# Last mixture of a two-layer kernel: four of its eight experts on 320 gathered slots each

## Chip, core and metric

The kernel runs on one core of one Trainium2 chip. The metric is the time of the program on the device in microseconds (us), median over runs. TensorE multiplies matrices (PE in the profile, PEld for its weight loads), VectorE is DVE, ScalarE is ACT, GpSimd is POOL, and SyncE (SP) issues DMAs.

## The reference, cut to what matters

1024 tokens of width 128 pass through cross attention, a mixture of 64 experts, a second cross attention, and a last mixture of 8 experts. Only the last mixture is changed:

```python
capacity = max(1, int(T * 1.25 / E))            # T = 1024, E = 8: 160
probs_full = softmax(xt @ Wr)
topv, topi = top_k(probs_full, 2)               # two experts for each token
topv = topv / sum(topv)
onehot = one_hot(topi, E)
rank = cumsum(onehot, axis=0)                   # per expert and per place k
keep = (rank <= capacity) * onehot
w = einsum('tk,tke->te', topv, keep)            # weight of each token and expert
h = gelu(einsum('td,edf->etf', xt, W1) + b1)    # f = 512
y = einsum('etf,efd->etd', h, W2) + b2
out = einsum('te,etd->td', w, y)
```

The rank counts first and second choices apart, so an expert has at most 2 x 160 = 320 weights that are not zero.

## The kernel before

Every engine runs one program written out by hand; semaphores tie them together, and each engine does its list strictly in order. The last mixture is computed for all tokens and all experts, with a weight of zero where a token is not routed. Its work is 64 tiles: for each of the 16 entries (expert, half of the tokens) of `QS`, four tiles of 128 hidden features by 512 tokens.

For a tile, PE makes the hidden product in three matmuls (`ffn_hidden`: operands are split into a high and a low part, so high x high, high x low, low x high), ACT applies Gelu twice to the PSUM bank (L747 writes the rounded high part `acth`, L751 the full value `act`), DVE subtracts them to get the low part `actl` (L1657), and PE adds three more matmuls into the output bank of that entry (`ffn_out`), two tiles later. Once in four tiles PE spreads the weights of one entry over the partitions (`weight_rows`, the `selw` matmul), and DVE copies that (L1669), multiplies it with the output (`weighted`, L1588) and adds it to the running sum (`summed`, L1602). `rows_at` sets the tile at which this is done.

POOL splits each expert's two weight matrices into high and low parts (`split_weights`, L546 a rounding copy and L547 a subtraction, two of each per expert) as the weights come in. Two experts' parts fit in `splits`, so an expert's split waits for the matmuls of the expert two before. SP loads the weights into a ring of three (`expert_weights`).

The first tiles lie beside the end of the second attention. A common slot counter `s` orders all engines; tile `n` has slot `LAG + 64 + n`. At fixed slots (`STATISTICS`, `NORMALISE`, `ROUTER_RANKS`, `ROUTER_WEIGHTS` and so on, one number for each half of the tokens) lie the layer norm of the attention's result, the router and its ranks. `router_weights` (L1563 to L1577, on DVE) turns ranks into weights for one half, PE transposes them (L1150), ACT copies them to `wT` (L717), and only then does the first hidden product start. POOL makes the reciprocal roots of the layer norm (`power`, L457). In the first mixture, rows of tokens are gathered from DRAM by indirect DMAs that POOL issues (L501), 32 of 128 rows each. At the end PE transposes the sum, and DVE adds it to `x` (`layer_sum`, L1673), in three pieces that SP stores.

## Time and profile before

| | |
|---|---|
| median of 3 runs | 362.95 us (362.40 to 363.37) |
| profiled execution | 363.82 us, of which the span is 361.9 us |
| granted clock of TensorE over the span | 0.926 |
| PE / DVE / ACT / POOL busy | 306.4 / 247.7 / 192.0 / 127.1 us |
| last mixture, first hidden product to the end | 248.9 to 361.9 us |

The span is the time from the first to the last instruction. Busy time is a union over instructions, and matmuls overlap in the array, so a matmul's own duration is longer than its share of the time.

### The profile page before, as it was taken

The numbers are of one execution on the slowest core, as the hardware profiler recorded it, in microseconds if no ns is written. First come the engines' busy times: TensorE is split into PE (matmuls) and PEld (weight loads), VectorE is DVE, ScalarE is ACT, GpSimd is POOL, SyncE is SP. The second block draws the span as 40 slices with busy tenths as digits, with TensorE's granted clock in tenths as the row PEclk, the third lists the DMA queues.
The fourth block names the chain that finished last, engine by engine and source line by source line (L and its number), as shares of the span: only waits on it lengthen the run. The fifth ranks groups of instructions, "written<-read, shape, count | busy, mean of one in ns | idle before, by whom it ended". The sixth has DMA issues, their size and how long they took to land.

```text
span 361.9 us, 6232 instructions
## 1 busy us (share of the span) xinstructions
PE 306.4 (85%) x2260; PEld 209.4 (58%) x2260; DVE 247.7 (68%) x574; ACT 192.0 (53%) x351; POOL 127.1 (35%) x146
## 2 busy tenths in 40 slices
PE   2996939668888888984579999999898999999995
PEld 1575424357767677872115455545565777777773
DVE  2776895525575554458497778664779888998876
ACT  1463212132344224443135767776886888888881
POOL 5682455644214429153224401110103633253100
PEclk9997677969999999999556999999999999999998
DMA  6962392356563553400604300030000211000001
GB/s 217 274 244 88 82 179 29 26 38 143 135 129 56 133 135 21 164 12 23 140 1 103 62 5 2 3 120 1 0 2 0 69 49 58 3 0 0 2 1 58
DMA packets 12633, 25.37 MB, mean 70 GB/s; under 512 B 2051, under 2 KB 5403, under 8 KB 12347
## 3 DMA queue, kind: packets, MB, share of 16 engines
q1 hardware_dynamic: 11323, 22.22, 21.8%
q0 software_dynamic: 1024, 2.10, 6.8%
q10 hardware_dynamic: 256, 0.66, 0.6%
q8 instruction: 18, 0.29, 0.3%
q14 instruction: 12, 0.10, 0.1%
HBM read 20.94 MB, written 3.93 MB: 69 GB/s over the span
## 4 chain that ended last, share of the span: by engine, by line
PE 64%; DVE 16%; ACT 7%; DMA 5%; issue 4%; POOL 3%; SPq 0%; DVEq 0%; POOLq 0%; ACTq 0%
PE bank L757 55%; PE bank L966 3%; DVE score L1611 2%; PE bank L954 2%; DMA x<-in_x 2%; DVE xn L1278 1%; DMA big<-q_parts 1%; DMA xg<-normalised,slot_token 1%; POOL rstd L457 1%; DVE st L1265 1%; PE bank L904 1%; PE bank L786 1%; POOL big L511 1%; DVE pbuf L1409 1%; POOL xg L501 1%
## 5 line engine op out<-in xcount | busy, mean ns | idle before, releaser
L757 PE MATMUL bank<-frbuf,splits 128*128 128x512 f32 x384 | 95.8, 399 | 1.3 <-DVE frbuf L1657 1.0
L757 PEld LDWEIGHTS bank<-frbuf,splits 128*128 128x128 f32 x384 | 69.7, 188 | 21.5 <-issue 5.3
L1657 DVE TENSOR_TENSOR frbuf<-pbuf,frbuf 128x512 fp32r<-128x512 f32 x64 | 52.4, 829 | 12.0 <-ACT pbuf L751 11.5
L501 POOL DMA_INDIRECT xg<-normalised,slot_token x32 | 34.2, 1068 | 51.9 <-DVE slot_token L1429 44.6
L1611 DVE TENSOR_REDUCE score<-bank 128x2 f32<-128x512 f32 x64 | 42.2, 687 | 14.4 <-PE bank L757 13.6
L747 ACT ACTIVATE frbuf<-bank,biases 128x512 fp32r<-128x512 f32 x64 | 44.2, 691 | 13.2 <-PE bank L757 9.8
L723 ACT ACTIVATE pbuf<-bank 128x512 f32<-128x512 f32 x64 | 37.1, 598 | 15.9 <-PE bank L757 15.6
L751 ACT ACTIVATE pbuf<-bank,biases 128x512 f32<-128x512 f32 x64 | 43.8, 684 | 0.0
L1435 DVE CAST splits<-bank 128x1024 fp32r<-128x1024 bf16 x16 | 19.6, 1224 | 31.8 <-PE bank L757 21.6
L757 PE MATMUL bank<-ks,big 128*128 128x256 bf16 x128 | 29.6, 323 | 6.4 <-DVE score L1611 3.7
L757 PE MATMUL bank<-splits,frbuf 128*128 128x512 f32 (+1 forms) x144 | 32.0, 373 | 0.8 <-ACT frbuf L668 0.8
L546 POOL CAST splits<-ew 128x512 fp32r<-128x512 f32 x16 | 13.1, 818 | 45.8 <-PE bank L757 45.8
L640 ACT COPY ctxT<-bank 128x512 f32<-128x512 f32 x8 | 4.7, 586 | 46.0 <-PE bank L904 46.0
L757 PEld LDWEIGHTS bank<-splits,frbuf 128*128 128x128 f32 x144 | 24.5, 188 | 5.2 <-ACT splits L646 1.0
L757 PE MATMUL bank<-big,ks 128*128 128x256 bf16 x128 | 25.3, 285 | 0.4 <-ACT pbuf L723 0.4
L757 PEld LDWEIGHTS bank<-ks,big 128*128 128x128 bf16 x128 | 10.0, 106 | 25.1 <-DVE score L1611 13.7
L457 POOL TENSOR_TENSOR rstd<-veps,mhalf 128x4 f32<-128x4 f32 (+1 forms) x10 | 9.4, 940 | 38.8 <-DVE veps L1270 36.5
L547 POOL TENSOR_TENSOR splits<-ew,splits 128x512 fp32r<-128x512 f32 x16 | 21.9, 1370 | 1.3
L646 ACT CAST splits<-bank 128x1024 fp32r<-128x1024 bf16 x16 | 16.2, 1011 | 8.2 <-PE bank L954 8.2
L757 PE MATMUL bank<-pbuf,vaug 128*9 128x256 f32 x256 | 19.7, 381 | 0.0
L531 POOL CAST nmp<-score 128x16 bf16<-128x16 f32 x8 | 1.6, 196 | 44.4 <-DVE score L1611 44.4
L757 PE MATMUL bank<-xnT,packa 128*88 128x512 f32 (+2 forms) x28 | 16.2, 706 | 1.1 <-ACT xnT L590 1.0
(194 smaller groups left out, 495.7 us busy)
## 6 DMA issues: line engine op xcount, KB each, us to landing
big<-in_w SPq DMA_DIRECT2D x8, 704.0 KB
ew<-in_ew SPq DMA_DIRECT2D x16, 256.0 KB, 3.2
big<-in_w SPq DMA_DIRECT2D x8, 352.0 KB
ks<-k_parts SPq DMA_DIRECT2D x4, 512.0 KB, 8.8
k_parts<-parts SPq DMA_DIRECT2D x2, 768.0 KB, 4.8
big<-q_parts SPq DMA_DIRECT2D x8, 192.0 KB
x<-in_x SPq DMA_DIRECT2D x1, 512.0 KB, 5.5
k_parts<-parts SPq DMA_DIRECT2D x1, 512.0 KB, 2.8
```

The source lines that it names most:

```text
L457: pool.tensor_tensor(out=rstd[:, cs], in0=veps[:, cs], in1=mhalf[:, 0:n], op=ALU.pow).then_inc(ln_rstd, 1)
L501: pool.indirect_dma_start(out=xg[:, g % 2, j, :], out_offset=None, in_=xn_dram, in_offset=bass.IndirectOffsetOnAxis(ap=slot_token[:, g % 3 ...
L546: chained(pool.tensor_copy(high[:, e % 2, :], ew[:, e % RING1, i, :]))
L547: pool.tensor_tensor(out=low[:, e % 2, :], in0=ew[:, e % RING1, i, :], in1=high[:, e % 2, :].bitcast(F32), op=ALU.subtract).then_inc(split, 1)
L646: a.copy(PTs[:, j, :], bank[4][:, :].bitcast(BF16)).then_inc(e_PTa, 1)
L723: a.activation(prob1[:, e % NPROB, :], bank[2 + e % 2][:, :], ACT.Exp).then_inc(a_exp, 1)
L747: a.activation(acth[:, n % NA, :], bank[n % 3][:, :], ACT.Gelu, bias=bias).then_inc(f_hi, 1)
L751: a.activation(act[:, n % 4, :], bank[n % 3][:, :], ACT.Gelu, bias=bias).then_inc(f_act, 1)
L757: return pe.matmul(out_, lhsT, rhs, start=start, stop=stop, skip_group_check=True)
L1435: v.tensor_copy(PTs[:, j, :], bank[3][:, :].bitcast(BF16)).then_inc(e_PTv, 1)
L1611: v.tensor_reduce(nm1[:, c, 2 * hp:2 * hp + 2], bank[m % 2][:, :].rearrange("p (h k) -> p h k", h=2), X, ALU.max, negate=True).then_inc(a_ ...
L1657: v.tensor_tensor(out=actl[:, n % NA, :], in0=act[:, n % 4, :], in1=acth[:, n % NA, :].bitcast(F32), op=ALU.subtract).then_inc(f_lo, 1)
```

## The change

Experts 0, 1, 2 and 7 stay as they are. Experts 3, 4, 5 and 6 (`SPARSE`) are computed on 320 slots each, two for each of the 160 places of a first or second choice. The order is the three first experts on either half, then the four on slots, then expert 7: 12 entries and 48 tiles, of which 16 are 320 columns wide and 32 are 512 wide.

For each half of the tokens DVE works out, ahead of the weights, the slot of each of a token's two choices (`didx`; a row that has none gets a number out of bounds) and puts both weights into four columns behind the token's normalised row, beside the row's numbers. POOL scatters those rows, 132 floats long, to DRAM: 16 indirect DMAs of 128 rows, half of them between the two `power` steps. The table in DRAM, and that for returned rows, is filled with zeros and out-of-bounds numbers during the first mixture by two DMAs of SP (0.68 and 1.05 MB). SP waits for all scatters, loads the rows of the four experts in 12 DMAs, and then loads the weights of experts 6 and 7. PE transposes an expert's rows, DVE makes high and low parts (`xsT`), and the tile work follows on 320 columns. An expert's output gets its bias, is transposed back, scaled by the weight column and scattered by POOL, three indirect DMAs for each expert, to a table with one row for each token and choice. At the end SP and ACT load that table, and DVE (first half) and POOL (second half) add its two rows to `x`.

`splits` and the ring hold three experts now. To make room, buffers of the first mixture share memory with others (`rk` in `packc`, `xg` in the third weight buffer, `sil`, `gv`, `gT` in `parts`), and the third weight load waits for the last gathered rows.

```diff
-QS = [(0, 0), (1, 0), (0, 1), (1, 1)] + [(e, h2) for e in range(2, 8) for h2 in range(2)]
+XT_AT, Y_AT, YT_AT, YS_AT = -2, 5, 6, 6
+SPARSE = (3, 4, 5, 6)
+DENSE_FIRST = [(e, h2) for h2 in range(2) for e in range(S0)]
+DENSE_LAST = [(e, h2) for e in range(S0 + NS, E1) for h2 in range(2)]
+QS = DENSE_FIRST + [(e, None) for e in SPARSE] + DENSE_LAST
...
+        def returned_rows(queue, h2):
+            for j in range(2):
+                queue.wait_ge(y_out[j], 48 * NS // 2)
+            for k in range(2):
+                at = k * T + h2 * T // 2
+                queue.dma_start(ysum[:, k, 4 * h2:4 * h2 + 4, :], y_dram[at:at + T // 2].rearrange(
+                    "(c p) d -> p c d", p=P)).then_inc(ys_in[h2], 16)
...
+                if g == RING0:
+                    sp.wait_ge(z_row, 2)
+                    sp.dma_start(disp_dram.rearrange("(p r) w -> p r w", p=P),
+                                 view(zrow, (0, NS * ROWS1 // P), (1, XW))).then_inc(z_out, 16)
+                    sp.dma_start(y_dram.rearrange("(p r) d -> p r d", p=P),
+                                 view(zrow, (0, 2 * T // P), (1, P))).then_inc(z_out, 16)
...
-            for e in range(RING1, E1):
+            for e in range(RING1, 2 * RING1):
                 sp.wait_ge(f_w2, e - RING1 + 1)
                 expert_weights(e)
+            sp.wait_ge(d_rows, 16 * 2 * NC)
+            for j in range(NS):
+                dispatched_rows(j)
+            for e in range(2 * RING1, E1):
+                sp.wait_ge(f_w2, e - RING1 + 1)
+                expert_weights(e)
+            returned_rows(sp, 0)
...
+            def dispatch_rows(h2):
+                pool.wait_ge(r_slot, 2 * h2 + 2)
+                pool.wait_ge(z_out, 32)
+                for c in range(4 * h2, 4 * h2 + 4):
+                    for k in range(2):
+                        pool.indirect_dma_start(
+                            out=disp_dram, in_=xn[:, c, :], in_offset=None,
+                            out_offset=bass.IndirectOffsetOnAxis(ap=didx[:, c, k:k + 1], axis=0),
+                            bounds_check=NS * ROWS1 - 1, oob_is_err=False).then_inc(d_rows, 16)
...
             power(8)
+            dispatch_rows(0)
             power(9)
-            for e in range(2, E1):
+            dispatch_rows(1)
+            for e in range(RING1, E1):
                 for i in range(2):
                     split_weights(e, i)
+                if e >= 2 * RING1:
+                    return_rows(e - 2 * RING1)
+            for j in range(E1 - 2 * RING1, NS):
+                return_rows(j)
+            pool.wait_ge(x3_sb, NC)
+            pool.wait_ge(ys_in[1], 32)
+            chained(pool.tensor_tensor(out=x[:, 4:8, :], in0=x[:, 4:8, :], in1=ysum[:, 0, 4:8, :],
+                                       op=ALU.add))
+            pool.tensor_tensor(out=x[:, 4:8, :], in0=x[:, 4:8, :], in1=ysum[:, 1, 4:8, :],
+                               op=ALU.add).then_inc(x4_y, 1)
...
+            def dispatched_operands(j):
+                v.wait_ge(xs_ps, j + 1)
+                if j >= 1:
+                    v.wait_ge(f_H, NF * (Q0 + j))
+                chained(v.tensor_copy(xsT[:, 0, :], bank[7][:, 0:ROWS1]))
+                v.tensor_tensor(out=xsT[:, 1, :], in0=bank[7][:, 0:ROWS1],
+                                in1=xsT[:, 0, :].bitcast(F32), op=ALU.subtract
+                                ).then_inc(xs_sb, 1)
...
+            def returned_weighted(j):
+                v.wait_ge(xs_k, 2 * j + 2)
+                v.wait_ge(y_ps, j + 1)
+                if j >= 2:
+                    v.wait_ge(y_out[j % 2], 48 * (j // 2))
+                for a, n in enumerate((P, P, REST1)):
+                    ins = v.tensor_scalar(yrow[0:n, j % 2, a, :], bank[5 + j % 2][0:n, chunk(a)],
+                                          xs[0:n, j, a, P + a % 2:P + a % 2 + 1], None, ALU.mult)
+                ins.then_inc(y_sc, 1)
...
+            def returned_sum():
+                xh = x[:, 0:4, :]
+                v.wait_ge(ys_in[0], 32)
+                chained(v.tensor_tensor(out=xh, in0=xh, in1=ysum[:, 0, 0:4, :], op=ALU.add))
+                chained(v.tensor_tensor(out=xh, in0=xh, in1=ysum[:, 1, 0:4, :], op=ALU.add))
...
             for at in (0, TB):
-                weighted(2 * E1 - 1, at, TB)
-            layer_sum(0)
+                weighted(NQ - 1, at, TB)
             for at in (0, TB):
-                summed(2 * E1 - 1, at, TB)
-            layer_sum(1)
-            layer_sum(2)
+                summed(NQ - 1, at, TB)
+            returned_sum()
+            for i in range(len(LAST_CHUNKS)):
+                layer_sum(i)
```

Line numbers of the changed kernel differ: PE's matmuls are L891 there (L757 before), the tile's subtraction L1883 (L1657).

DVE in `router_weights`, either half, before: from ranks (`sres<-bank,roh`) to the three parts of the weights (`wparts`).

```order
L1563 SCALAR_TENSOR_TENSOR sres<-bank,roh 128x64
L1568 TENSOR_TENSOR sres<-sres,rtv 128x64
L1571 TENSOR_TENSOR sres<-sres 128x32
L1573 CAST wparts<-sres 128x4x8
L1574 TENSOR_TENSOR sres<-sres,wparts 128x32
L1576 CAST wparts<-sres 128x4x8
L1577 TENSOR_TENSOR wparts<-sres,wparts 128x4x8
```

The same place now (`didx` holds the slots, `xn` the rows to be sent):

```order
L1736 SCALAR_TENSOR_TENSOR sres<-bank,roh 128x64
L1741 TENSOR_TENSOR sres<-bank,soff 128x32
L1745 TENSOR_TENSOR sres<-sres 128x32
L1747 TENSOR_REDUCE sres<-sres 128x8
L1748 TENSOR_SCALAR didx<-sres 128x8
L1750 COPY xn<-rtv 128x4x2
L1751 TENSOR_TENSOR sres<-sres,rtv 128x64
L1754 TENSOR_TENSOR sres<-sres 128x32
L1756 CAST wparts<-sres 128x4x8
L1757 TENSOR_TENSOR sres<-sres,wparts 128x32
L1759 CAST wparts<-sres 128x4x8
L1760 TENSOR_TENSOR wparts<-sres,wparts 128x4x8
```

Five instructions stand between the ranks and the weights that were not there.

POOL from the second layer norm on, now (before: both `power` rows in one, then the splits of experts 2 to 7 without a break):

```order
L546 TENSOR_TENSOR rstd<-veps,mhalf 128x4
L654 DMA dispatched<-xn,didx 1280x132 x8
L546 TENSOR_TENSOR rstd<-veps,mhalf 128x4
L654 DMA dispatched<-xn,didx 1280x132 x8
L644 CAST splits<-ew 128x512
L645 TENSOR_TENSOR splits<-ew,splits 128x512
...
L665 DMA returned<-ctxT,big 2048x128 x3
L644 CAST splits<-ew 128x512
L645 TENSOR_TENSOR splits<-ew,splits 128x512
...
L665 DMA returned<-ctxT,big 2048x128 x9
L689 TENSOR_TENSOR x<-x,ks 128x512
L691 TENSOR_TENSOR x<-x,ks 128x512
```

The 28 scatters and two sums share POOL's list with the splits of experts 3 to 7; the splits of experts 0 to 2 lie in the attention.

PE where the first gathered expert begins, now (`xsT` are its 320 columns, L1357 its transposes):

```order
L891 MATMUL bank<-frbuf,splits 128x512 x6
L1357 MATMUL bank<-ident,big 128x128 x2
L1357 MATMUL bank<-ident,big 128x64
L891 MATMUL bank<-frbuf,splits 128x512 x9
L891 MATMUL bank<-xsT,splits 128x320 x3
L891 MATMUL bank<-frbuf,splits 128x512 x3
L891 MATMUL bank<-xsT,splits 128x320 x3
L891 MATMUL bank<-biased,selw 128x512
```

The transposes stand two tiles ahead of the first hidden product on slots, behind the hidden product of tile 22.

## Rows read from the trace of the kernel before

**Rows 1.** Page, first line: the span.

```profile
span 361.9 us, 6232 instructions
```

**Rows 2.** Chain of work that ended last, in time: start, us, what.

```profile
260.13 1.43 POOL rstd L457
...
276.39 77.37 PE bank L757 x320
```

**Rows 3.** Timeline of PE, steady tiles: start, us, engine, line, out<-in, count.

```profile
296.05 0.38 PE L757 MATMUL bank<-biased,selw 24*128 24x512 bf16 x1
296.37 5.73 PE L757 MATMUL bank<-frbuf,splits 128*128 128x512 f32 x24
302.03 0.38 PE L757 MATMUL bank<-biased,selw 24*128 24x512 bf16 x1
```

**Rows 4.** Timeline of DVE: router weights of either half.

```profile
246.36 0.23 DVE L1568 TENSOR_TENSOR sres<-sres,rtv 128x64 f32<-128x64 f32 x1
...
247.51 0.19 DVE L1577 TENSOR_TENSOR wparts<-sres,wparts 128x32 bf16<-128x32 f32 x1
...
273.11 0.22 DVE L1563 SCALAR_TENSOR_TENSOR sres<-bank,roh 128x64 f32<-128x64 f32 x1
...
274.36 1.14 DVE L1574 TENSOR_TENSOR sres<-sres,wparts 128x32 f32<-128x32 f32 x1
```

**Rows 5.** Timeline of POOL at the second of these places.

```profile
274.14 1.31 POOL L547 TENSOR_TENSOR splits<-ew,splits 128x512 fp32r<-128x512 f32 x1
```

**Rows 6.** DMA issues: KB each, median us to landing.

```profile
normalised<-xn SPq DMA_DIRECT2D x2, 256.0 KB, 2.3
```

**Rows 7.** Timeline of SP, first mixture: weights of two groups.

```profile
80.46 0.36 SPq L334 DMA_DIRECT2D big<-in_w  x1
...
92.30 0.34 SPq L334 DMA_DIRECT2D big<-in_w  x1
```

**Rows 8.** Timeline of PE: eight matmuls of 256 columns.

```profile
160.91 1.20 PE L757 MATMUL bank<-splits,frbuf 128*128 128x256 f32 x8
```

**Rows 9.** Groups of ACT by shape, a Gelu: count, busy us, mean ns, idle before.

```profile
L747 ACT ACTIVATE frbuf<-bank,biases 128x512 fp32r<-128x512 f32 x64 | 44.2, 691 | 13.2 <-PE bank L757 9.8
```

**Rows 10.** Groups of DVE by shape, same columns.

```profile
L1657 DVE TENSOR_TENSOR frbuf<-pbuf,frbuf 128x512 fp32r<-128x512 f32 x64 | 52.4, 829 | 12.0 <-ACT pbuf L751 11.5
...
L1669 DVE COPY vbuf<-bank 128x512 f32<-128x512 f32 x16 | 10.9, 682 | 0.0
L1602 DVE TENSOR_TENSOR qkbuf<-qkbuf 128x512 f32<-128x512 f32 x13 | 8.8, 681 | 0.0
...
L1602 DVE TENSOR_TENSOR qkbuf<-qkbuf 128x256 f32<-128x256 f32 x2 | 0.8, 422 | 0.1
```

**Rows 11.** Groups of POOL by shape: the two halves of a split.

```profile
L547 POOL TENSOR_TENSOR splits<-ew,splits 128x512 fp32r<-128x512 f32 x16 | 21.9, 1370 | 1.3
L546 POOL CAST splits<-ew 128x512 fp32r<-128x512 f32 x16 | 13.1, 818 | 45.8 <-PE bank L757 45.8
```

**Rows 12.** The gathers: ns min/median/max of all 32 (tile view).

```profile
L501 POOL DMA_INDIRECT xg<-normalised,slot_token x32: 938/944/2742, 55.7 to 136.1; - x32
```

**Rows 13.** Timeline of POOL, first mixture: two gathers of one group.

```profile
64.34 2.74 POOL L501 DMA_INDIRECT xg<-normalised,slot_token  x1 [2.50 <-DVE slot_token L1429]
67.39 0.94 POOL L501 DMA_INDIRECT xg<-normalised,slot_token  x1 [0.30 <-issue]
```

**Rows 14.** Timeline of DVE at the start of that group.

```profile
63.98 2.29 DVE L1409 TENSOR_TENSOR ew<-rk,iota_s 128x4096 bf16<-128x4096 bf16 x1
```

**Rows 15.** Chain of work, first mixture: a gather up to its landing.

```profile
69.89 4.57 DMA xg<-normalised,slot_token
```

**Rows 16.** Timeline of DVE at the end: the last two pieces of the sum.

```profile
358.70 0.95 DVE L1673 TENSOR_TENSOR x<-x,bank 128x256 f32<-128x256 f32 x2
```

**Rows 17.** Two stretches: length, busy us of PE, PEld, DVE, ACT, POOL, granted clock.

```profile
168.00:171.00 3.00, 1.14 (x4) 0.50 (x4) 2.46 (x11) 1.18 (x3) 0.69 (x1) 1.00 0.23 66
171.00:174.00 3.00, 1.50 (x4) 0.79 (x4) 1.31 (x4) 0.78 (x2) 1.99 (x1) 0.63 0.72 151
```

More of the change, by code:

```diff
@@ L69, with dense_count, sparse_at, width @@
 TILE0 = NB * NH
-QS = [(0, 0), (1, 0), (0, 1), (1, 1)] + [(e, h2) for e in range(2, 8) for h2 in range(2)]
 def rows_at(q):
-    return min(4 * q + 5, 62)
+    return min(NF * q + 5, NT - 2)
+def dense_count(q):
+    return q if q < Q0 else q - NS
+XT_AT, Y_AT, YT_AT, YS_AT = -2, 5, 6, 6
+def sparse_at(j, step):
+    return NF * (Q0 + j) + step
+def width(q):
+    return P * NF if QS[q][1] is not None else ROWS1
 SCALE1 = 1.0 / float(HD) ** 0.5
-SLOTS = LAG + 64 + 64 + 2
 E1, F1 = 8, 512
@@ L1200, in weight_rows, with dispatched_transposes @@
                     pe.wait_ge(a_oun, 2 * NB)
                 else:
-                    pe.wait_ge(f_wbc, q - 1)
-                mm(bank[5 + q % 2][:, :], selw[:, e, :], wT[:, half(h2)]).then_inc(f_bc, 1)
+                    pe.wait_ge(f_wbc, dq - 1)
+                if q >= Q0:
+                    pe.wait_ge(y_sc, NS)
+                mm(bank[5 + dq % 2][:, :], selw[:, e, :], wT[:, half(h2)]).then_inc(f_bc, 1)
+            def dispatched_transposes(j):
+                pe.wait_ge(xs_in[j], 48)
+                if j == 0:
+                    pe.wait_ge(r_wT, 2)
+                else:
+                    pe.wait_ge(xs_sb, j)
+                for a, n in enumerate((P, P, REST1)):
+                    ins = pe.transpose(bank[7][:, a * P:a * P + n], xs[0:n, j, a, 0:P],
+                                       ident[0:n, 0:n])
+                ins.then_inc(xs_ps, 1)
@@ L1242, in _ @@
                             head_values(hg, kc)
-                for q in range(2 * E1):
-                    if n == rows_at(q):
+                for q in range(NQ):
+                    if n == rows_at(q) and QS[q][1] is not None:
                         weight_rows(q)
+                for j in range(NS):
+                    if n == sparse_at(j, XT_AT):
+                        dispatched_transposes(j)
                 if 2 <= n < NT + 2:
                     ffn_out(n - 2)
+                for j in range(NS):
+                    if n == sparse_at(j, YT_AT):
+                        returned_transposes(j)
             for i in range(len(LAST_CHUNKS)):
@@ L1651, in _ @@
                     continue
+                for j in range(NS):
+                    if n == sparse_at(j, Y_AT):
+                        returned(j)
                 v.wait_ge(f_act, n + 1)
@@ L1664, in _ @@
                         summed(q)
[L1665 to L1669 removed]
+                for j in range(NS):
+                    if n == sparse_at(j, XT_AT):
+                        dispatched_operands(j)
+                    if n == sparse_at(j, YS_AT):
+                        returned_weighted(j)
+                for q in range(NQ):
+                    if n == rows_at(q) and QS[q][1] is not None:
+                        dq = dense_count(q)
+                        v.wait_ge(f_bc, dq + 1)
+                        v.tensor_copy(wbc[:, dq % 2, :], bank[5 + dq % 2][:, :]).then_inc(f_wbc, 1)
+            def returned_sum():
[3 more added lines that the diff above has]
+                chained(v.tensor_tensor(out=xh, in0=xh, in1=ysum[:, 1, 0:4, :], op=ALU.add))
             def layer_sum(i):
```

232 lines of the change are left out of this document (169 added, 63 removed).

## The prediction

> **What bounds the kernel now.** I read the page first for the span, 361.9 us [rows 1]; the profiled execution took 363.82 us, 0.87 us above the median of 362.95, so a saving worked out on the trace is subtracted from the median. Then I read the chain of work that ended last, in order of time: from 276.39 us to 353.8 it is one piece of PE, 320 matmuls [rows 2]. The last mixture is therefore bound by the columns that PE streams, not by what feeds it. Before that piece the chain jumps between engines: the layer norm, the router, the reciprocal root on POOL. Then I read the steady tiles on PE's timeline: one `selw` matmul begins at 296.05, the next at 302.03, and between them lie 24 matmuls of 512 columns, that is four tiles in 5.98 us, 1.495 us for one [rows 3]. ACT and DVE wait for PE there.
>
> **What is removed.** 64 tiles become 32 wide and 16 narrow ones. The 32 wide tiles that go are eight entries in the steady part: 8 x 5.98 = 47.84 us of path.
>
> **The router.** Five DVE instructions come between the ranks and the weights, for either half. On the first half six starts lie between 246.36 and 247.51, 0.23 us apart [rows 4], so five more are 1.15 us. Behind them wait PE's transposes, ACT's copy to `wT` and the first hidden product: on the path, +1.15. On the second half one subtraction took 1.14 us instead of the 0.19 of a like one [rows 4], as POOL's split ran beside it [rows 5]. In the changed kernel POOL makes no split there (it waits for this very `didx`), so 0.95 goes and 1.15 comes: +0.2.
>
> **Moved or hidden work, costed at nothing.** Two zero stores of 1.72 MB stand on SP's queue behind the weights of group 3. At 2.3 us for 256 KB (the store of normalised rows) [rows 6] they are 15.5 us at most. The next weights are issued one period later, 92.30 against 80.46 [rows 7], and are used two periods after that: 24 us of cover; the gathers beside them could cost 0 to 3. The split of expert 2 moves into the attention, where POOL waits most of the time. The shared buffers add no wait that ends late: the third weight load waits for rows transposed before it was issued.
>
> **The narrow tiles.** 16 tiles of 320 columns, four per expert. PE: 24 matmuls of 512 take 5.73 us, 0.239 each [rows 3]; eight of 256 take 1.20, 0.150 each [rows 8]; in between, 320 columns are 0.172, so 24 x 0.172 = 4.13, plus six transposes at no more than 0.15: 5.0 us per expert. ACT: eight Gelus, at most the wide 0.691 each [rows 9], 5.5; in fact less. DVE: 0.681 at 512 and 0.422 at 256 columns give 0.487 at 320 and 0.29 at 128 [rows 10]. Four subtractions 1.95, the operands' copy and residual 0.97, bias 0.49, three scalings 0.88, two copies on 32 partitions 0.38: 4.67. To that comes the wait for POOL. In the kernel before a subtraction takes 0.829 on average instead of 0.681, 64 x 0.148 = 9.5 us over the twelve splits that lie beside tiles, 0.79 for each; six splits fall into the narrow part, 6 x 0.79 / 4 = 1.18 per expert. DVE then needs 5.85 us per expert and is the last; 4 x 5.85 = 23.4. The bounds are PE's 20.0 and, with each of four subtractions waiting half a 1.37 us split [rows 11], 4 x 7.4 = 29.6.
>
> **The wait for the rows.** The kernel before scatters nothing. The nearest row is a gather of 128 rows by the same engine: 0.944 us median and 0.30 to the next [rows 12, 13], 1.245 in all. The longest took 2.742 [rows 12]. That one began while DVE ran an operation with two SBUF inputs of 2.29 us, and ended after it [rows 13, 14]. In the wide tiles such operations hold 57% of DVE's time (four subtractions and one sum of 0.681 in 5.98), so a scatter that has to wait for the one in progress waits 0.57 x 0.34 = 0.2 us. I take S = 1.5 us per scatter, nearer the median than the longest. The second half's slots are ready at 273.11 + 1.15 + 0.25 + 1.15 = 275.66. Eight scatters, landing, three issues on SP (0.35 each) and the load follow. A stored 256 KB lands in 2.3 [rows 6], a gather took 4.57 with its issue in a loaded stretch [rows 15]; I take 2.8 for the scatter and 2.3 for the load. Rows are there at 281.8 + 8S = 293.8. PE comes to the transposes behind tile 22, three tiles before 296.05 and 1.35 later: 292.9. It waits 0.9 us, and ACT and DVE drain behind it. The first eight scatters begin near 247.5 and must not delay the second `power`, which ran at 260.13 [rows 2] and comes 1.15 later: they are out at 259.5, cost nothing, and begin to cost above S = 1.7.
>
> The Trainium skill (SBUF — State Buffer, section "SBUF: two separate sides") says that GpSimd cannot write a DMA's descriptors while DVE runs a 2-port operation, and that one with two SBUF inputs contends only with a GpSimd operation that reads SBUF. The last mixture's DVE operations read PSUM or two inputs. By descriptor writing alone a scatter would then cost its unhindered 1.245, rows would be there at 291.8, and the wait of 0.9 would be gone; rows 13 and 14 show a gather held by an operation with two inputs, and I go by them.
>
> **The end.** `returned_sum` adds two DVE additions of 0.681 between the last sum and `layer_sum`: 1.36. POOL's two additions (1.37 each, as L547) have two SBUF inputs as well and fall into the same microseconds: 0 to 2.1 more, taken as 1.0. Together +2.4.
>
> **The sum.** 361.9 + 1.15 + 0.2 - 47.84 + 23.4 + 0.9 + 2.4 = 342.1 in the trace, a saving of 19.8; on the median 343.2 us. A difference of 0.3%, 1.1 us, is about what a measurement of this kernel tells from no change.
>
> **Rivals.**
>
> *PE sets the pace.* The splits meet the subtractions less than I think and the rows are in time: 20.0 instead of 23.4, no wait, 1.4 at the end. 361.9 + 1.35 - 47.84 + 20.0 + 1.4 = 336.8, on the median 337.9. For it: DVE's own sum is 4.67, under PE's. Against: POOL is nearly never idle from the scatters on.
>
> *POOL's list decides.* From 275.66 POOL has eight scatters, ten splits of 0.818 + 1.370 [rows 11], twelve scatters back, then 2.8 landing, 0.7 issue and 2.3 load, 2.7 for its sums, 0.85 for two pieces of `layer_sum`, and 2.25 from the last of these (358.70 + 0.95 = 359.65) to the end [rows 1, 16]: 309.2 + 20S. At S = 1.5 that is 339.2, three below the sum, so it is hidden; it overtakes at S = 1.65. At S = 2.0 it gives 349.2, on the median 350.2. For it: a write to DRAM with a bounds check is not the gather that I priced. Against: half of the gathers lie within 6 ns of the shortest [rows 12].
>
> *Slower than before.* The same list with every scatter at the price of the longest gather, 2.742 + 0.30 = 3.04: 309.2 + 60.9 = 370.1, on the median 371.1. It decides from S = 2.64. That needs a scatter more than twice the usual gather, all the time.
>
> *The clock.* PE is granted 2.4 GHz through the last mixture. It was granted half after a stretch with 1.14 of 3 us busy [rows 17]. If a late start of the narrow part does that, PE's 4.13 doubles, 9.2 per expert instead of 5.85: +13.4, on the median 356.6. Against: the stretch with 1.14 of 3 was itself granted 2.4 throughout, and PE has 5.0 us of work in every 5.85 there. The Trainium skill (TensorE: Matmul & The Clock Gate, section "HAM oscillation — how this bites in real kernels") says that a wait for a DMA between bursts of matmuls brings the half rate back. [...]
>
> **Chances.** Forecast (340 to 347) 0.50; PE's pace 0.18; POOL's list 0.20; slower 0.07; clock 0.05. The range goes from 336, a little under the PE rival, to 356, POOL's list at S = 2.3, and leaves out the slower rival and the ends of the others, under 2 in 10. Faster by over 0.3%: all but the slower rival and a sliver at its border, 0.92; same 0.01; slower 0.07.
>
> **What would show it.** In the trace after: five DVE rows between L1736 and L1751, about 0.23 apart; L654 at 1.2 to 1.7 us from start to start; PE idle before L1357 for about a microsecond, released by a DMA; an expert on slots every 5.8 us, with DVE's L1883 over 0.487; wide tiles still 1.495; POOL's L665 done before the last `ffn_out`, and L1907 not waiting long for its load. Scatters of 2 us or more, a narrow expert near 5.0 or above 7, or a granted clock below 1.00 behind tile 22 would make the sum wrong at that step.

## The result, and the profile after

| | before | after |
|---|---|---|
| median, us | 363.02 (8 runs, 362.1 to 363.37) | 350.94 (8 runs, 349.85 to 352.7) |
| ratio to before | | 0.967, 95% interval 0.965 to 0.9691 |
| profiled execution, us | 363.82 | 350.5 |
| its span, us | 361.9 [rows 1] | 348.7 |

The kernel is faster by 12.1 us, and by 13.2 in the trace. Forecast were 343.2 us and a saving of 19.8: the sign is right, the time lies inside the range of 336 to 356, and some 6.6 us of the trace's saving are missing. To find them, I cut both traces at the same three places.

First the chain of work that ended last, after: start, us, what. It answers to [rows 2].

```profile
256.06 0.97 POOL dispatched L654
257.03 6.04 issue
263.11 1.46 POOL rstd L546
...
334.83 5.62 DMA ks<-returned
340.59 1.25 POOL x L689
```

The single piece of PE, 77 us long, is gone. In its place the chain names two things that the forecast held to be hidden: the first scatters of rows, ahead of the second reciprocal root, and the load of the returned rows.

PE's timeline after: start, us, engine, line, out<-in, count, and in brackets the idle time before and what ended it. It answers to [rows 3].

```profile
247.51 0.34 PE L1284 MATMUL bank<-identb,wparts 128*24 128x128 bf16 x3 [1.16 <-DVE wparts L1760]
...
254.90 0.60 PE L1243 MATMUL bank<-ident,qkbuf 128*128 128x128 f32 x4
...
259.02 0.33 PE L1250 MATMUL bank<-ident,vbuf 128*128 128x128 f32 x1 [1.93 <-DVE vbuf L1845]
...
286.45 0.38 PE L891 MATMUL bank<-biased,selw 24*128 24x512 bf16 x1
286.76 5.73 PE L891 MATMUL bank<-frbuf,splits 128*128 128x512 f32 x24
292.43 0.38 PE L891 MATMUL bank<-biased,selw 24*128 24x512 bf16 x1
...
299.06 0.68 PE L891 MATMUL bank<-xsT,splits 128*128 128x320 f32 x3 [1.64 <-issue]
...
306.26 0.68 PE L891 MATMUL bank<-xsT,splits 128*128 128x320 f32 x3 [1.78 <-issue]
...
312.66 0.69 PE L891 MATMUL bank<-xsT,splits 128*128 128x320 f32 x3 [1.69 <-issue]
...
318.79 0.68 PE L891 MATMUL bank<-xsT,splits 128*128 128x320 f32 x3 [1.42 <-POOL splits L645]
...
336.25 0.49 PE L891 MATMUL bank<-frbuf,splits 128*128 128x512 f32 x1 [0.27 <-DVE frbuf L1883]
```

The wide tiles keep their pace: `selw` at 286.45 and 292.43, 5.98 us for four tiles as before. Ahead of the first product of each expert on slots PE stands idle for 1.4 to 1.8 us. The last wide product ends at 336.74, and 12 us pass to the end of the span. In the kernel before, the same product and tile 24's Gelu stand here (timelines of PE and of ACT):

```profile
355.83 0.50 PE L757 MATMUL bank<-frbuf,splits 128*128 128x512 f32 x1 [0.27 <-DVE frbuf L1657]
```

```profile
294.80 0.69 ACT L747 ACTIVATE frbuf<-bank,biases 128x512 fp32r<-128x512 f32 x1
```

ACT's timeline after: the Gelu of tile 24, the first on slots, and that of tile 40, the first wide one behind them.

```profile
299.77 0.53 ACT L879 ACTIVATE frbuf<-bank,biases 128x320 fp32r<-128x320 f32 x1 [1.75 <-PE bank L891]
...
323.68 0.69 ACT L879 ACTIVATE frbuf<-bank,biases 128x512 fp32r<-128x512 f32 x1 [0.18 <-PE bank L891]
```

With these rows the 13.2 us fall into three parts, each after minus before:

| stretch | before | after | difference | forecast |
|---|---|---|---|---|
| start to the Gelu of tile 24 | 294.80 | 299.77 | +4.97 | +2.25 |
| from there to the end of the last wide product | 61.53 | 36.97 | -24.56 | -24.44 |
| from there to the end of the span | 5.57 | 11.96 | +6.39 | +2.4 |

The middle, where the change does its work, came out to 0.1 us; below it turns out that two errors cancel there. The misses are ahead of it, 2.7 us, and behind it, 4.0.

DVE's timeline after (columns as in PE's) shows the first of the five new router instructions and the one behind the fifth, two late starts beside the first scatters, and the first sum of returned rows:

```profile
245.26 0.19 DVE L1741 TENSOR_TENSOR sres<-bank,soff 128x32 f32<-128x32 f32 x1
...
246.08 0.22 DVE L1751 TENSOR_TENSOR sres<-sres,rtv 128x64 f32<-128x64 f32 x1
...
254.09 0.26 DVE L1844 RECIPROCAL score<-bank 128x16 f32<-128x16 f32 x1 [3.96 <-PE bank L1243]
...
258.38 0.26 DVE L1844 RECIPROCAL score<-bank 128x16 f32<-128x16 f32 x1 [2.55 <-remote]
...
339.95 0.69 DVE L1907 TENSOR_TENSOR x<-x,ks 128x512 f32<-128x512 f32 x1 [1.44 <-DMA ks<-returned]
```

The reciprocal at 258.38 waits for the transposes that PE began at 254.90 and ended at 255.50, and DVE had been free since 255.83. It started only 1.35 us after the last of the eight scatters (256.06 + 0.97 = 257.03). "remote" means that the profile found no releaser.

The scatters themselves (line view: ns min/median/max of all 16), a subtraction on slots (groups by shape: count, busy us, mean ns, idle before), and the loads at the end (DMA issues: KB each, median us to landing):

```profile
L654 POOL DMA_INDIRECT dispatched<-xn,didx x16: 966/972/1308, 247.0 to 287.6; - x16
```

```profile
L1883 DVE TENSOR_TENSOR frbuf<-pbuf,frbuf 128x320 fp32r<-128x320 f32 x16 | 10.3, 649 | 3.4 <-ACT pbuf L883 3.3
```

```profile
ks<-returned SPq DMA_DIRECT2D x2, 256.0 KB, 4.6
ks<-returned ACTq DMA_DIRECT2D x2, 256.0 KB, 5.0
```

POOL's last instruction and the end of the span (348.7) will matter below; POOL's timeline after:

```profile
341.92 1.59 POOL L691 TENSOR_TENSOR x<-x,ks 128x512 f32<-128x512 f32 x1
```

### The profile page after: what moved, and what is told of

It reads as the page before. It is cut to its first block, busy times and chain, and to the rows that moved or that the text cites. A ratio compares the mean times of both kernels' runs of the same rounds, so it can differ in the third digit from the quotient of the medians.

```text
span 348.7 us, 6090 instructions
## 1 busy us (share of the span) xinstructions
PE 279.8 (80%) x2180; PEld 190.7 (55%) x2180; DVE 228.2 (65%) x578; ACT 165.9 (48%) x319; POOL 156.4 (45%) x182
## 3 DMA queue, kind: packets, MB, share of 16 engines
q10 hardware_dynamic: 1312, 1.18, 1.1%
## 4 chain that ended last, share of the span: by engine, by line
PE 54%; DVE 16%; issue 9%; DMA 7%; POOL 6%; ACT 6%; POOLq 1%; ACTq 0%; DVEq 0%; SPq 0%; another core or an unknown queue 0%
PE bank L891 44%; PE bank L1100 3%; PE bank L1088 2%; DVE score L1831 2%; POOL dispatched L654 2%; DMA packc<-in_packc 2%; DMA ks<-returned 2%; DMA big<-q_parts 1%; DMA ew<-normalised,slot_token 1%; DVE pbuf L1582 1%; POOL ew L599 1%; PE bank L1038 1%; POOL big L609 1%; DVE xn L1451 1%; ACT parts L796 1%
## 5 line engine op out<-in xcount | busy, mean ns | idle before, releaser
L891 PE MATMUL bank<-frbuf,splits 128*128 128x512 f32 (+1 forms) x240 | 60.4, 387 | 0.8 <-DVE frbuf L1883 0.4
L599 POOL DMA_INDIRECT ew<-normalised,slot_token x32 | 33.9, 1058 | 51.4 <-DVE slot_token L1602 44.1
L891 PEld LDWEIGHTS bank<-frbuf,splits 128*128 128x128 f32 x240 | 41.6, 188 | 11.9 <-issue 3.4
L1883 DVE TENSOR_TENSOR frbuf<-pbuf,frbuf 128x512 fp32r<-128x512 f32 (+1 forms) x48 | 36.3, 765 | 9.8 <-ACT pbuf L883 7.1
L879 ACT ACTIVATE frbuf<-bank,biases 128x512 fp32r<-128x512 f32 (+1 forms) x48 | 30.6, 637 | 17.2 <-PE bank L891 15.5
L891 PE MATMUL bank<-ks,big 128*128 128x256 bf16 x128 | 29.0, 318 | 6.5 <-DVE score L1831 3.7
L891 PE MATMUL bank<-splits,frbuf 128*128 128x512 f32 (+1 forms) x144 | 32.0, 373 | 0.8 <-ACT frbuf L800 0.8
L883 ACT ACTIVATE pbuf<-bank,biases 128x512 f32<-128x512 f32 (+1 forms) x48 | 30.3, 631 | 0.0
L654 POOL DMA_INDIRECT dispatched<-xn,didx x16 | 16.2, 1015 | 27.9 <-DVE xn L1750 23.6
L891 PEld LDWEIGHTS bank<-splits,frbuf 128*128 128x128 f32 x144 | 24.5, 188 | 5.2 <-ACT splits L778 1.0
L891 PE MATMUL bank<-big,ks 128*128 128x256 bf16 x128 | 24.8, 281 | 0.4 <-ACT pbuf L855 0.4
L891 PEld LDWEIGHTS bank<-ks,big 128*128 128x128 bf16 x128 | 9.6, 104 | 25.6 <-DVE score L1831 13.9
L891 PE MATMUL bank<-pbuf,vaug 128*9 128x256 f32 x256 | 19.7, 381 | 0.0
L546 POOL TENSOR_TENSOR rstd<-veps,mhalf 128x4 f32<-128x4 f32 (+1 forms) x10 | 9.4, 944 | 22.2 <-DVE veps L1443 19.8
L891 PE MATMUL bank<-xnT,packa 128*88 128x512 f32 (+2 forms) x28 | 15.2, 668 | 1.5 <-ACT xnT L722 1.4
## 6 DMA issues: line engine op xcount, KB each, us to landing
returned<-vbuf SPq DMA_DIRECT2D x1, 1024.0 KB, 14.6
dispatched<-vbuf SPq DMA_DIRECT2D x1, 660.0 KB, 10.2
```

The costliest lines, as they stand in the source:

```text
L599: pool.indirect_dma_start(out=xg[:, g % 2, j, :], out_offset=None, in_=xn_dram, in_offset=bass.IndirectOffsetOnAxis(ap=slot_token[:, g % 3 ...
L654: pool.indirect_dma_start(out=disp_dram, in_=xn[:, c, :], in_offset=None, out_offset=bass.IndirectOffsetOnAxis(ap=didx[:, c, k:k + 1], axi ...
L879: a.activation(acth[:, n % NA, 0:w], bank[n % 3][:, 0:w], ACT.Gelu, bias=bias).then_inc(f_hi, 1)
L883: a.activation(act[:, n % 4, 0:w], bank[n % 3][:, 0:w], ACT.Gelu, bias=bias).then_inc(f_act, 1)
L891: return pe.matmul(out_, lhsT, rhs, start=start, stop=stop, skip_group_check=True)
L1883: v.tensor_tensor(out=actl[:, n % NA, 0:w], in0=act[:, n % 4, 0:w], in1=acth[:, n % NA, 0:w].bitcast(F32), op=ALU.subtract).then_inc(f_lo, 1)
```

## The experiments

Three suspects stand in the rows above: the first eight scatters, the single buffer of the slots' operands, and the end with its loads. The first four kernels take each away alone and then all together. Times are medians; ratios are to the kernel before, run beside it, and the kernel after stands at 0.967 (0.965 to 0.9691).

### The first scatters behind the second root

```diff
             power(8)
-            dispatch_rows(0)
             power(9)
+            dispatch_rows(0)
             dispatch_rows(1)
```

> The first eight scatters stand behind the second reciprocal root on POOL instead of ahead of it; nothing else is changed. Theory: they hold up the last chunks of the attention and with them the second router half by about 3 us (the second root came at 263.11 where before had 260.13), and in the new place nothing waits for them: 351 - 2.7 = 348.2 us (347.5 to 349), the second root back near 260. Rival 1: the 3 us come from the longer router code and the other order of instructions, not from the scatters: 351 +/- 0.5. Rival 2: the delay goes along with the scatters and strikes the second router half at 262 to 273: 350 to 351.5, with the second root at 260 but the second weights as late as now.

Measured: 349.75 us, ratio 0.9633 (0.9606 to 0.966), 1.2 us less than after. Timelines of PE and of POOL in this run:

```profile
248.10 0.34 PE L1284 MATMUL bank<-identb,wparts 128*24 128x128 bf16 x3 [1.12 <-DVE wparts L1760]
```

```profile
260.47 1.42 POOL L546 TENSOR_TENSOR rstd<-veps,mhalf 128x4 f32<-128x4 f32 x1 [22.96 <-DVE veps L1443]
```

From the router's transposes to the second root are 12.37 us, as in before (247.75 to 260.13), against 15.60 in after. The late starts of DVE there are gone, so the first theory holds for the trace: 3.2 us belong to the scatters' place. Little of it came along with them: from the second root to the second half's ranks pass 13.40 us, against 12.99 in after. The time gained only 1.2, less than the theory's 2.7, and the intervals of the two ratios just overlap. At tile 21 this run is 2.2 us ahead of after, at its last wide product 2.0, at the issue of the last loads 1.0: POOL had to wait for DVE's last scaling, which was late in its turn, 1.12 us behind six return scatters in a row (the sixth ended at 325.70):

```profile
326.82 0.86 DVE L1810 TENSOR_SCALAR ctxT<-bank,big 128x128 f32<-128x128 f32 x3 [0.96 <-remote]
```

ACT's Gelu started at the same moment, 326.81. After has six in a row there too, and no wait names "remote".

### Returned rows as one piece per partition

```diff
-pattern=[[T, 2], [P, NC]], base=0, channel_multiplier=1
+pattern=[[T, 2], [1, NC]], base=0, channel_multiplier=NC
...
-y_dram[at:at + T // 2].rearrange("(c p) d -> p c d", p=P)
+y_dram[k * T:(k + 1) * T].rearrange("(p c) d -> p c d", p=P)[:, 4 * h2:4 * h2 + 4, :]
```

> The returned rows are laid out in DRAM so that each partition reads its four rows of a half as one piece of 2 KB instead of four pieces of 512 B; bytes and number of loads are the same. Theory: the last loads (four of 256 KB, 4.6 to 5.0 us to landing, 16 queues' engines 0.96 busy) are slow for their small pieces: landing falls to about 2.5 us and the kernel to 351 - 2.3 = 348.6 us (348 to 349.5). Rival: bytes decide, or rows freshly written are read slowly: landing stays near 4.8 us and the time at 351 +/- 0.5.

Measured: 352.16 us, ratio 0.9702 (0.9673 to 0.9732), no gain. The loads landed a little sooner (DMA issues):

```profile
ks<-returned SPq DMA_DIRECT2D x2, 256.0 KB, 4.0
ks<-returned ACTq DMA_DIRECT2D x2, 256.0 KB, 4.3
```

My theory of small pieces fell: pieces four times as large save at most 0.6 us of 4.8, not 2.3, and nothing of the time. Even the 0.6 is not clear, as other runs with the small pieces landed in 3.9 to 4.9. Later runs show what counts more. Where ACT's two loads started 3 to 4 us behind SP's, each pair landed in 2.6 to 2.8 us; all four at once take 3.6 to 5.0. The Trainium skill (DMA: Bandwidth & Descriptors, "Anatomy of one DMA — SWDGE (gpsimd) path") gives a fit of 2.0 us and the bytes at 436 GB/s for a DMA of that path. Estimated with it, 1 MB takes 4.4 us and half of it 3.2. These loads go by other queues, and still lie near it.

### A second buffer for the slots' operands

```diff
+def xs_operand(j, r):
+    if j % 2:      # columns 320 to 479 of two rows of the activations' ring
+        at = 2 * T + r * NA * 512 + ROWS1
+        return view(frbuf[:, at:at + 1], (512, 2), (1, ROWS1 // 2))
+    return xsT[:, r, :].rearrange("p (a s) -> p a s", a=2)
...
-                if j >= 1:
-                    v.wait_ge(f_H, NF * (Q0 + j))
+                if j == 1:
+                    v.wait_ge(f_Y, NF * Q0)
+                if j >= 2:
+                    v.wait_ge(f_H, NF * (Q0 + j - 1))
...
-XT_AT, Y_AT, YT_AT, YS_AT = -2, 5, 6, 6
+XT_AT, Y_AT, YT_AT, YS_AT = -3, 5, 6, 6
```

> The transposed rows of the slots get a second buffer (in columns of the activations' ring that the narrow tiles leave free) and are written one tile earlier, so that an expert's first products no longer wait for the last ones of the expert before. Theory: the four waits of 1.64, 1.78, 1.69 and 1.42 us ahead of the slots' first products are this hand-over; without it the experts of 320 slots go at 5.0 to 5.3 us and PE ends 4 to 6 us earlier; the end gains less, since POOL's list of two splits and twelve scatters back to back then ends only about 2.8 us earlier: 351 - 2.8 = 348.1 us (346 to 349). Rival: VectorE's work, not the hand-over, sets the pace of these experts: the waits move to other tiles, 350 to 351.5.

Measured: 349.15 us, ratio 0.9606 (0.9571 to 0.9642), 1.8 us less, just above the range expected. ACT's timeline, the same two Gelus as above, and POOL's, the last return scatter:

```profile
298.65 0.53 ACT L887 ACTIVATE frbuf<-bank,biases 128x320 fp32r<-128x320 f32 x1
...
319.90 0.69 ACT L887 ACTIVATE frbuf<-bank,biases 128x512 fp32r<-128x512 f32 x1 [0.19 <-PE bank L899]
```

```profile
331.31 0.91 POOL L673 DMA_INDIRECT returned<-ctxT,big  x1 [0.30 <-issue]
```

The 16 tiles take 21.25 us instead of 23.91: 5.31 per expert, and the four waits are gone. So the late operands cost 0.67 us per expert. DVE is now busy for 20.48 of the 21.25 us and sets the pace. The end gained less, as expected. POOL's two splits and nine of the twelve scatters now stand back to back and end at 332.22, 0.96 earlier than in after. And ACT, which had not been held there before, waited twice for 2.3 us with releaser "remote", until 1.59 us after the last of nine scatters; the second of these waits:

```profile
333.81 0.69 ACT L887 ACTIVATE frbuf<-bank,biases 128x512 fp32r<-128x512 f32 x1 [2.31 <-remote]
```

### The three together

> The three edits of the runs beside it in one kernel: first scatters behind the second root, returned rows contiguous, two operand buffers. If their gains lie on one path and add up: 351 - 2.7 - 2.3 - 2.8 = 343.2 us (341.5 to 345). If one of them only uncovers the next (rows of the slots not there when PE comes sooner, POOL's scatters at the end), 345 to 348.

Measured: 346.48 us, ratio 0.9537 (0.9492 to 0.9583): 4.5 us less than after, more than the 1.2 and 1.8 that the first and the third gave alone, less than the 7.8 hoped for. The second case of the expectation is the true one: nine return scatters in a row end at 330.35, ACT waits beside and behind them (2.96 and 1.64 us, until 331.91), and its loads come only then, at 331.97.

### What holds the chain: rows, or scatters in a row

The first late start needed a cause. Two kernels keep the scatters in their old place and change one thing each: drop the rows by the bound, or leave out every second scatter. Both leave out rows of the first half's tokens, and so part of the result.

```diff
-bounds_check=NS * ROWS1 - 1, oob_is_err=False
+bounds_check=NS * ROWS1 - 1 if h2 else 0, oob_is_err=False
```

> As the kernel after, but the bound of the first eight scatters is 0, so that they are issued in the old place and time and drop all their rows (but row 0): the slots of the first half's tokens stay empty, part of the computation is left out. Measured by the distance from the first half's router transposes to the second reciprocal root: 12.4 us in before (247.75 to 260.13), 15.6 in after (247.51 to 263.11), 12.4 in the run with the scatters moved. Theory: issuing the scatters (POOL writing descriptors) holds up the signals from PE to VectorE and ScalarE: distance 15 to 16.5, as in after. Rival: the 256 packets of rows on the DMA engines do it: distance 12.4 to 13.

```diff
-                    for k in range(2):
+                    for k in range(1 + h2):
```

> As the kernel after, but of the first eight scatters only the four with the first choices are issued; the first half's second choices are left out of the slots. They end near 252.2 instead of 257. Theory: the hold-up lasts as long as scatters are issued: VectorE's late start at 254.09 stays within 1 us, that at 258.38 goes, and the distance from the router transposes to the second root is 13 to 14 us instead of 15.6. Rival: one or two scatters are enough to put the chain back by the whole 3 us: 15 to 16.

Measured in the first (351.79 us, one run), timelines of PE and of POOL:

```profile
247.53 0.34 PE L1284 MATMUL bank<-identb,wparts 128*24 128x128 bf16 x3 [1.12 <-DVE wparts L1760]
```

```profile
263.65 1.45 POOL L546 TENSOR_TENSOR rstd<-veps,mhalf 128x4 f32<-128x4 f32 x1 [7.09 <-DVE veps L1443]
```

and in the second (348.01 us, one run; it moves fewer rows, so its time is no verdict):

```profile
247.34 0.34 PE L1284 MATMUL bank<-identb,wparts 128*24 128x128 bf16 x3 [1.16 <-DVE wparts L1760]
```

```profile
260.09 1.46 POOL L546 TENSOR_TENSOR rstd<-veps,mhalf 128x4 f32<-128x4 f32 x1 [8.33 <-DVE veps L1443]
```

Without rows the distance is 16.1 us, so the bytes play no part, and a scatter that drops its rows still takes 0.97. Its packets are not gone: the queue shows 256 in either trace, with 0.01 MB instead of 0.15. That they are not the cause is not shown. With four scatters the distance is 12.75 us, 0.4 over before, and no wait names "remote". No load of instructions lies between 247 and 262 us in after, so a late one is not the cause there. A third kernel keeps all eight and puts a pause in the middle:

```diff
                 for c in range(4 * h2, 4 * h2 + 4):
+                    if h2 == 0 and c == 2:
+                        pool.wait_ge(d_rows, 64)
```

> As the kernel after, but POOL waits, between the fourth and the fifth of the first eight scatters, until the first four have landed. Theory: a signal of PE comes late only when more than some four scatters stand in a row without a pause (eight: yes, four: no), so that with the pause the distance from the first router transposes to the second root is 12.5 to 13.5 us instead of 15.6. Rival: scatters issued past 251 us hold the chain, pause or not: 15 to 16.5.

Measured: 348.71 us (one run). PE's transposes came at 247.66 (timeline of POOL: the fifth scatter and the root):

```profile
254.01 0.97 POOL L656 DMA_INDIRECT dispatched<-xn,didx  x1 [1.94 <-DMA dispatched<-xn,didx]
...
260.49 1.45 POOL L546 TENSOR_TENSOR rstd<-veps,mhalf 128x4 f32<-128x4 f32 x1 [1.68 <-DVE veps L1445]
```

12.83 us, although the scatters run on to 258.8. So in this place it takes a row of more than four without a pause; that scatters are still being issued is not enough. What exactly is held these runs don't tell. The late reciprocals on DVE and the late Gelus on ACT wait for PE's matmuls, while at 255 to 259 us in after DVE's signal to PE and ACT's to DVE arrive in time. And not each row does it. The eight of the second half, 278.06 to 288.55 in after, hold nobody up, and the moved eight, 262.07 to 272.36, cost 0.4 us; but six return scatters in a row delayed DVE by 0.6 to 1.0 us in three of seven runs that have them at the same place of the list. What the place adds is open. The Trainium skill (SBUF — State Buffer, "SBUF: two separate sides") has only the pair shared by VectorE and GpSimd contended, with ScalarE never waiting there. As ScalarE is held as well, that port alone is not the cause.

### Splits ahead of the returns

```diff
             for e in range(RING1, E1):
                 for i in range(2):
                     split_weights(e, i)
-                if e >= 2 * RING1:
-                    return_rows(e - 2 * RING1)
-            for j in range(E1 - 2 * RING1, NS):
+            for j in range(NS):
                 return_rows(j)
...
-yrow = ctxT[:, 0:6 * P]
+yrow = big[:, XS + 2 * ROWS1:XS + 2 * ROWS1 + NS * 3 * P]
```

> On top of the three edits together: POOL makes both splits of the last expert before the first return scatters instead of between them, and the weighted rows have four buffers, so that VectorE waits for no scatter's landing. Theory: POOL's list from 310.29 to 330.35 (two pairs of splits' operations, 4.7 us, and twelve scatters of 1.28, back to back) sets the end in the run with three edits; the splits then lie in POOL's idle time at 308 to 312 and the last scatter ends 2 to 3 us earlier: 346.5 - 2.5 = 344 us (343 to 345). Rival: PE's and VectorE's part ends as late and sets the end (PE ended at 337.3 there): 345.5 to 347.

Measured: 345.6 us, ratio 0.9513 (0.9492 to 0.9533). Timelines of POOL (the last scatter) and of ACT (a late Gelu):

```profile
326.80 0.91 POOL L673 DMA_INDIRECT returned<-big  x1 [0.30 <-issue]
```

```profile
328.86 0.69 ACT L885 ACTIVATE frbuf<-bank,biases 128x512 fp32r<-128x512 f32 x1 [4.39 <-remote]
```

The scatters end 2.6 us earlier, at 327.71, as meant, but the time falls by 0.9, with overlapping intervals. Twelve scatters now stand in one row, and ACT is held 4.39 us until 1.15 us behind them. The rival was right that PE's part then sets the end. The wait explains it in the trace: the chain that ended last passes through it.

### Halves in turn, and a pause among the returns

```diff
-            for k in range(2):
+            for h2 in (1, 0):      # queue SP loads choice 0, ACT choice 1
```

> On top of the run before it: each of the two queues loads one choice's rows, second half first, so that POOL's half lands first and its two sums (3.1 us) start while the other half is still on its way. Theory: POOL's sums start 1 to 1.5 us sooner after the issue than now (5.3 us) and the end goes with them: 1 us less than the run before it. Rival: the four loads share the DMA engines and land together whatever their order: no change (within 0.5).

Measured: 344.4 us, ratio 0.9494 (0.9449 to 0.9539). It is 1.2 below the run before it, with overlapping intervals: inconclusive. The trace cannot settle it, since ACT's loads were issued 3 us late behind a hold of 5.08 us. So I tried the pause that had helped the first eight:

```diff
                 pool.wait_ge(y_sc, j + 1)
+                if j == 2:
+                    pool.wait_ge(y_out[1], 48)
```

> On top of the run with the halves in turn: between the return scatters of the second and of the third expert POOL waits until the second's have landed, so that no more than six stand in a row. Theory: ScalarE's wait of 5.1 us for a signal of PE at 322 to 327 goes, PE's part ends 3 to 5 us earlier, POOL's list 1 to 2 us later, and the loads behind it set the end: 342 us (341 to 343.5). Rival: the hold-up comes with any scatters there, and the pause only puts the end off: 345 to 346.5.

Measured: 344.95 us (342.46 to 345.92), ratio 0.9506 (0.9484 to 0.9529). In the trace, that of the fastest run, the theory holds (timelines of POOL, the first scatter behind the pause, and of ACT, the last Gelu):

```profile
320.17 0.97 POOL L675 DMA_INDIRECT returned<-big  x1 [1.94 <-DMA returned<-big]
```

```profile
325.80 0.69 ACT L887 ACTIVATE frbuf<-bank,biases 128x512 fp32r<-128x512 f32 x1 [0.63 <-issue]
```

No Gelu waits over 0.7 us there, and the last wide product ends at 328.35 instead of 334.98. The span is 340.7 instead of 343.4, but the median has not moved, and the 342 expected was not reached. The other four runs of this kernel were 1.2 to 3.5 us slower than the traced one; why, is open. With the old layout:

> The run with the pause, with the returned rows laid out as in the kernel after (pieces of 512 B). Theory: the layout is worth the 0.6 us that the landings differed by when it was changed alone (4.0 to 4.3 against 4.6 to 5.0): 0.5 to 1 us above the run with the pause. Rival: nothing waits for the loads by then: no difference (within 0.4).

Measured: 344.38 us, ratio 0.9488 (0.9473 to 0.9504), no difference clear of the noise. So no worth of the layout can be shown, and the last three kernels stand together, 6.0 to 6.6 us below after.

### The last sums off POOL

The tail behind the last piece of the sum kept changing: 2.25 us in before, 4.3 in after (344.37 to 348.7), 2.6 with the splits moved. POOL's last instruction fits it: 343.51 to 348.7 is 5.2 us, and in the runs with one edit and with three, where it ended at 342.36, 344.52, 342.24 and 339.98, the span ended 5.2 to 5.3 us later as well. Only where POOL ended earlier does the last store set the end.

```diff
-            chained(pool.tensor_tensor(out=x[:, 4:8, :], in0=x[:, 4:8, :], in1=ysum[:, 0, 4:8, :],
-                                       op=ALU.add))
-            pool.tensor_tensor(out=x[:, 4:8, :], in0=x[:, 4:8, :], in1=ysum[:, 1, 4:8, :],
-                               op=ALU.add).then_inc(x4_y, 1)
...
             for i in range(len(LAST_CHUNKS)):
+                if i < 2:
+                    returned_sum(i)      # both halves on VectorE
                 layer_sum(i)
```

> As the kernel after, with the second half's two sums of returned rows on VectorE instead of POOL, and nothing else. Theory: the program ends 5.2 us after POOL's last instruction (after: 343.51 to 348.7; the same 5.2 to 5.3 in the four runs with one edit or with three), later than the 1.9 us that the last store would need; without POOL's sums, which end late, the last store sets the end: VectorE's last piece as now near 344.4, the end 2.3 to 2.6 us behind it instead of 4.3, 351 - 1.9 = 349 us (348.5 to 349.8). Rival 1: the longer tail belongs to the returned rows, not to POOL: the tail stays 4.3, 350.5 to 351.5. Rival 2: two sums more on VectorE put its last piece off by their 1.4 us: 350 to 351 with a tail of 2.5.

Measured: 346.59 us, ratio 0.9555 (0.9522 to 0.9588), 4.3 us less than after with one edit, where 1.9 was expected. DVE's timeline at the end (span 345.7):

```profile
339.05 1.42 DVE L1902 TENSOR_TENSOR x<-x,ks 128x512 f32<-128x512 f32 x2 [1.11 <-DMA ks<-returned]
340.50 0.69 DVE L1908 TENSOR_TENSOR x<-x,bank 128x512 f32<-128x512 f32 x1
341.11 1.41 DVE L1902 TENSOR_TENSOR x<-x,ks 128x512 f32<-128x512 f32 x2
342.55 0.75 DVE L1908 TENSOR_TENSOR x<-x,bank 128x256 f32<-128x256 f32 x2
```

The tail is 345.7 - 343.30 = 2.4, and from the last wide product (336.17) to the end pass 9.53 us instead of 11.96. Alone, DVE does all four sums and three pieces in 4.25 us, 0.17 less than the two engines did in after, whose sums held each other up: the second of DVE's took 1.71 there. So the tail goes with POOL's sums, and not with the returned rows. The two traces differ by 3.0 us, 2.4 of them here and 0.6 ahead of it; the medians differ by 4.3, and the other 1.3 have no trace. I did not try this edit together with the pauses.

## Why the prediction came out as it did

**The removed tiles: right.** The wide tiles still take 1.495 us each.

**The router: right in kind, too dear.** Five rows take 0.82 us of DVE (245.26 to 246.08) where I added 1.15, as two of them overlap. PE's wait ahead of the transposes grew from 0.30 to 1.16. On the second half the stretch from the ranks to the weights became 0.43 shorter (2.83 to 2.40) where I had +0.2: POOL's split was gone from there, as foreseen.

**The zero stores: hidden, as said.** They landed 10.2 and 14.6 us after their issues, under the 15.5 of the bound, and PE came to the router's transposes at 247.51, 0.24 before the kernel before.

**The scatter's price: between the two forecasts.** The second eight took 10.5 us, S = 1.31, where I had taken 1.5 from a gather that a two-input operation of 2.29 us had held; these operations are 0.69 long here, and no scatter of the 16 took over 1.308. The Trainium skill's rule (SBUF — State Buffer, "SBUF: two separate sides") led to 1.245, and the measurement is nearer to that. So the rows were there in time. The wait of 0.9 for them did not occur: PE went from the tiles to the transposes without a pause.

**"They are out at 259.5, cost nothing": this step failed.** They were out at 257.03, earlier than said, and put the second root off by 3.2 us nevertheless; moving them gained 1.2 us of time. I had priced them as POOL's time, which nobody but POOL was to wait for. The moved scatters and the pause show that these eight in a row hold up the chain beside them; the dropped rows show that it isn't their bytes. By what means stays open.

**The narrow tiles: size right, reason half right.** 23.91 us for four experts, 5.98 each, against 5.85. But DVE's own pace is less: its subtractions took 0.649 instead of the 0.487 that I had without POOL, 0.65 per expert for the wait beside POOL where I had 1.18. That makes 4.67 + 0.65 = 5.32, and with two buffers the experts do run at 5.31. The rest, 0.67, is a hand-over that I had not seen. The single `xsT` is written only after the previous expert's last hidden product has read it, and DVE gets to it behind other work. Ahead of the first expert nobody has to be waited for, but DVE is late there as well: the transposes ended at 295.13, and it began to write `xsT` at 297.95, after three subtractions beside POOL's splits that took 4.49 us. PE waited 1.64, in the place of the 0.9 for the rows. The second buffer came with an earlier place in DVE's list, so that run does not part the two. Two errors of about half a microsecond per expert cancelled, and that the middle came out to 0.1 us is luck.

**The end: the step that was mis-sized most, +6.4 instead of +2.4.** The sums took 2.48 us, one of them slowed beside POOL's (339.95 to 342.43), near the 2.4. Three terms were missing: DVE's 1.44 wait for the load, 0.50 for POOL's half, and 2.05 of a tail that I had taken over from the kernel before, though POOL had no work at its end. The load was late since I had priced 1 MB by a store of 256 KB, 2.3 us [rows 6]; it took 4.6 to 5.0.

**The rivals.** PE's pace did not come. POOL's list did not decide at S = 1.31, as its border of 1.65 says: POOL still waited 1.71 us for DVE ahead of its last three scatters. With two buffers that wait was gone, and the last nine stood back to back. The granted clock was 1.00 up to PE's last products at 339, so the clock rival did not come either. The fall in [rows 17] stands ahead of the wait for a load, not behind it. The granted clock is 0.50 from 171.8 us on, and that wait of 2.29 us begins at 174.41 (timeline of PE in before):

```profile
171.98 0.69 PE L786 MATMUL bank<-ident,xn 128*128 128x128 f32 x2 [1.40 <-DVE xn L1278]
173.19 1.22 PE L757 MATMUL bank<-xnT,packa 128*128 128x256 f32 x2 [0.52 <-ACT xnT L590]
176.70 1.01 PE L757 MATMUL bank<-ks,big 128*128 128x256 bf16 x4 [2.29 <-DMA big<-q_parts]
```

At the fall PE was waiting for DVE's normalised rows. So these rows do not show that a wait for a load brings the half rate.

## What to carry to other kernels

Off the critical path is not the same as without effect: a long row of scatters on POOL made other engines start 1 to 5 us late, and in three runs a pause after four or six of them ended that. When work is moved to an engine that used to be idle at the end, its own tail has to be added. A buffer that passes from one expert to the next is worth a second one, written earlier, where its producer stands in a queue with other work: here 0.67 us per expert.

## What was not expected of the hardware

- Beside eight to twelve scatters in a row, instructions of DVE or ACT that waited for PE started late, after up to 5.1 us for which the profile names no releaser, and the last of them 1 to 2 us after the last scatter. Six in a row did it in three of seven runs, by 0.6 to 1.0 us. Four in a row cost 0.4 us; with a pause of 1.9 us in the middle eight cost 0.5 and twelve showed no such wait. The eight at 278 to 288.6 held nothing up. What is held is open.
- A scatter of 128 rows takes 0.97 us and 0.30 to the next, whether its rows are written or dropped.
- The program ends 4.9 to 5.3 us after POOL's last instruction, where that comes late, and 2.3 to 2.6 us after DVE's last piece where it doesn't.
- Four loads of 256 KB issued together landed after 3.6 to 5.0 us, two after 2.6 to 2.8; the size of the pieces, 512 B or 2 KB, made at most 0.6 us.
